# Sparse layers: slot rows weighted and added onto the stream in DRAM, one scatter at a time

**Profiler page.** One profiled execution on the slowest core, in us unless ns is written; L12 is line 12 of the kernel. 1 busy time (PEld: TensorE's weight loads), 2 busy tenths in 40 slices (PEclk: granted clock), 3 DMA queues, 4 the chain that ended last, 5 costly groups with the idle time before them and its releaser, 6 DMA issues. The chain is left out here.

```text
span 2574.2 us, 36290 instructions
## 1 busy us (share of the span) xinstructions
PE 2169.1 (84%) x12218; PEld 1293.4 (50%) x12219; DVE 1290.8 (50%) x2485; ACT 1078.4 (42%) x2195; POOL 645.0 (25%) x562
## 2 busy tenths in 40 slices
PE   5899999982867976999998599994958999676886
PEld 3333333351853541333334499993348999532554
DVE  5655555246136568888853300004660540355785
ACT  3424444430322631777775244442623444325111
POOL 1228888840421041000000122220002222120111
PEclk9999999995987986999999799997979999878898
DMA  2000000002640045234220766642047566300000
GB/s 67 5 1 9 14 14 14 22 26 81 207 128 1 1 152 66 34 46 56 35 34 26 263 202 202 200 145 88 1 165 265 196 197 201 121 11 1 1 1 33
DMA packets 141678, 214.34 MB, mean 83 GB/s; under 512 B 39648, under 2 KB 97692, under 8 KB 141548
## 3 DMA queue, kind: packets, MB, share of 16 engines
q1 hardware_dynamic: 131276, 186.10, 26.3%
q0 software_dynamic: 9696, 26.49, 2.7%
q10 hardware_dynamic: 576, 0.07, 0.0%
HBM read 182.00 MB, written 30.15 MB: 82 GB/s over the span
## 5 line engine op out<-in xcount | busy, mean ns | idle before, releaser
L2896 PE MATMUL experts_up_ps<-experts_rowT,experts_w 128*128 128x128 f32 x2864 | 340.4, 277 | 0.0
L2896 PEld LDWEIGHTS experts_up_ps<-experts_rowT,experts_w 128*128 128x128 f32 x2864 | 332.3, 194 | 0.2
L1828 ACT ACTIVATE heads_probs<-heads_score_ps 128x512 f32<-128x512 f32 x512 | 267.8, 602 | 141.7 <-PE heads_score_ps L1768 141.7
L1844 DVE TENSOR_REDUCE heads_part_max<-heads_shared_ps 128x2 f32<-128x1024 f32 x256 | 300.1, 1221 | 52.7 <-PE heads_shared_ps L1746 51.8
L3060 DVE TENSOR_TENSOR experts_y<-experts_down_ps,experts_b_now 128x256 f32<-128x256 f32 x78 | 33.1, 425 | 490.3 <-PE experts_down_ps L2906 490.1
L1331 POOL TENSOR_TENSOR core_xT<-core_xT,heads_probs 128x1024 f32<-128x1024 f32 (+1 forms) x112 | 264.1, 2358 | 24.7 <-ACT heads_probs L1504 11.0
L2964 ACT ACTIVATE experts_hT<-experts_up_ps,experts_b_now 128x128 f32<-128x128 f32 x624 | 208.6, 368 | 84.8 <-PE experts_up_ps L2896 66.5
L1543 DVE TENSOR_REDUCE heads_part_max<-heads_shared_ps 128x1 f32<-128x512 f32 x256 | 164.5, 686 | 146.5 <-PE heads_shared_ps L1373 146.3
L2845 POOL DMA_INDIRECT y_dram<-experts_y,experts_index x101 | 102.1, 1011 | 451.1 <-DVE experts_y L3060 407.3
L1504 ACT ACTIVATE heads_probs<-heads_score_ps 128x1024 f32<-128x1024 f32 x128 | 131.2, 1025 | 177.5 <-PE heads_score_ps L1400 176.2
L1768 PE MATMUL heads_score_ps<-heads_q,heads_k 66*128 66x512 f32 x512 | 187.8, 447 | 4.0 <-ACT heads_probs L1828 4.0
(11 more groups left out here) (564 smaller groups left out, 3228.4 us busy)
## 6 DMA issues: line engine op xcount, KB each, us to landing
experts_w<-in_L_ffn_W SPq DMA_DIRECT2D x39, 1024.0 KB, 4.6
experts_w<-in_L_ffn_w SPq DMA_DIRECT2D x39, 1024.0 KB
experts_w<-in_L_ffn_W SPq DMA_DIRECT2D x23, 512.0 KB
experts_w<-y_dram SPq DMA_DIRECT2D x20, 512.0 KB, 6.8
experts_b_now<-in_L_ffn_b SPq DMA_DIRECT2D x78, 128.0 KB
heads_q<-l_queries SPq DMA_DIRECT2D x32, 256.0 KB, 12.2
heads_k<-l_keys SPq DMA_DIRECT2D x32, 256.0 KB, 14.0
l1f_w<-in_L_ffn_W SPq DMA_DIRECT2D x8, 1024.0 KB, 10.7
```

What stands on the lines that cost most here:

```text
L1828: act.activation(probs[:, t % SLOTS_OF_PROBS, r, :], score_ps[:, i % RING, :], ACT.Exp, scale=SC).then_inc(exp_done, 1)
L1844: dve.tensor_reduce(part_max[:, g % 2, 2 * pair:2 * pair + 2, s, x], two, AX.X, ALU.max).then_inc(shared_read, 1)
L2896: done = pe.matmul(up_ps[:, f % 4, 0:SLOT], w1_sb[:, u, c, f * P:(f + 1) * P], rowT[:, u % 2, c, :], start=(c == 0), stop=(c == DC - 1))
```

**Starting point.**

| | us |
|---|---|
| time, median of 3 runs | 2579.84 (2577.67 to 2583.59) |
| span of the profiled execution | 2574.2 |
| TensorE busy | 2169.1 (84%) |
| VectorE busy | 1290.8 (50%) |
| GpSimd busy | 645.0 (25%) |
| 101 scatters on GpSimd (issue only) | 102.1, 1.011 each |
| 101 gathers on GpSimd (issue only) | 99.0, 0.980 each |
| first sparse layer, scatters | 661.6 to 742.4 |
| first sparse layer, weighted sum and statistics | 747.66 to 759.3 |
| second and third sparse layer, row turns of two slots that follow each other | 1485.03 and 1492.28 |
| third sparse layer, weighted sum and statistics | 2231.38 to 2250.15 |
| third sparse layer, DMA in it | 192 GB/s mean |

**Computes.**

```python
# L0 (one expert a token, F = 512)
for e in range(E):
    gate = jnp.where(tok2exp == e, weights, 0.0)
    h = jax.nn.gelu(xt @ W1[e]) @ W2[e]
    out = out + gate[:, None] * h
# L1, L2 (two experts a token, F = 1024)
hid = jax.nn.relu(jnp.einsum('td,edf->etf', h, W1) + b1[:, None, :])
out_e = jnp.einsum('etf,efd->etd', hid, W2) + b2[:, None, :]
moe = jnp.einsum('etd,te->td', out_e, ew)
...
x = x + moe
```

**Change tried.** The weight of each row rides in two extra columns of the gathered rows, so that rows are 258 elements long. VectorE multiplies the slot's result by it as it leaves PSUM (with two choices it first picks the weight that belongs to the slot's row). The stream is stored to DRAM after the first four weight loads, and each scatter adds onto it. Two rows of a token can meet there, so a scatter waits until the one before has landed. A gather also waits for the result of the slot that used its buffer. At the end the stream is loaded back once, 2 MB, and only the statistics are taken.

```diff
-        self.rows_dram = nc.dram_tensor("rows_dram", [T, D], F32, kind="Internal").ap()
-        self.y_dram = nc.dram_tensor("y_dram", [2 * T + SLOTS_MOST * SLOT, D], F32, kind="Internal").ap()
+        self.rows_dram = nc.dram_tensor("rows_dram", [T, D + 2], F32, kind="Internal").ap()
+        self.sum_dram = nc.dram_tensor("sum_dram", [T + P, D], F32, kind="Internal").ap()
...
-            slots(sp, body, after_first=None if beside is None else load_beside)
+            def after_first():
+                if pending is not None:
+                    sp.wait_ge(completed, NT // TILES)
+                sp.dma_start(sum_dram[0:T, :].rearrange("(t p) d -> p t d", p=P), core.x[:]).then_inc(based, 16)
+                if beside is not None:
+                    sp.wait_ge(rows_out, 16)
+                    sp.wait_ge(inverted, 1)
+                    beside.load(sp)
+
+            slots(sp, body, after_first=after_first)
+            sp.wait_ge(based, 16)
             sp.wait_ge(scattered[0], 16 * ((SLOTS + 1) // 2))
             sp.wait_ge(scattered[1], 16 * (SLOTS // 2))
             for x in range(NT // TILES):
-                for k in range(K):
-                    first = k * T + x * TILES * P
-                    sp.dma_start(back[:, x, k, :, :], y_dram[first:first + TILES * P, :].rearrange(
-                        "(t p) d -> p t d", p=P)).then_inc(returned[x][k], 16)
+                sp.dma_start(core.x[:, x * TILES:(x + 1) * TILES, :], sum_dram[x * TILES * P:(x + 1) * TILES * P, :].rearrange(
+                    "(t p) d -> p t d", p=P)).then_inc(returned[x], 16)
...
             def gather(s):
                 if s >= WB:
                     pool.wait_ge(row_turned, s - WB + 1)
+                    pool.wait_ge(y_done, s - WB + 1)
...
             def scatter(s):
                 if s == 0:
                     pool.wait_ge(indexed, 2)
+                    pool.wait_ge(based, 16)
                 pool.wait_ge(y_done, s + 1)
-                pool.indirect_dma_start(y_dram, bass.IndirectOffsetOnAxis(index[:, 1, s:s + 1], 0),
-                                        y_sb[:, s % 2, :], None).then_inc(scattered[s % 2], 16)
+                if s:
+                    pool.wait_ge(scattered[(s - 1) % 2], 16 * ((s - 1) // 2 + 1))
+                pool.indirect_dma_start(sum_dram, bass.IndirectOffsetOnAxis(index[:, 1, s:s + 1], 0),
+                                        y_sb[:, s % 2, :], None, compute_op=ALU.add).then_inc(scattered[s % 2], 16)
...
+            if pending is not None:
+                for s in range(NT // TILES):
+                    add_pending(s)
 
             def body(s, u, i):
                 if has_bias:
                     dve.wait_ge(b2_loaded[u], 16 * (i + 1))
                 if not (isinstance(s, int) and s < 2):
                     dve.wait_ge(scattered[u % 2], 16 * (2 * i + u // 2))
+                dve.wait_ge(gathered[u], 16 * (i + 1))
+                gain_of = row_sb[:, u, D:D + 1]
+                if K == 2:
+                    dve.tensor_tensor(weight[:, u % 2, 0:1], row_sb[:, u, D:D + 1], by_choice[:, 0, bass.ds(s, 1)],
+                                      ALU.mult).then_inc(half_weight, 1)
+                    dve.tensor_tensor(weight[:, u % 2, 1:2], row_sb[:, u, D + 1:D + 2], by_choice[:, 1, bass.ds(s, 1)],
+                                      ALU.mult).then_inc(half_weight, 1)
+                    dve.wait_ge(half_weight, 2 * (s + 1))
+                    dve.tensor_tensor(weight[:, u % 2, 0:1], weight[:, u % 2, 0:1], weight[:, u % 2, 1:2], ALU.add).then_inc(chosen_by, 1)
+                    gain_of = weight[:, u % 2, 0:1]
                 dve.wait_ge(down_done, s + 1)
                 if has_bias:
                     dve.tensor_tensor(y_sb[:, u % 2, :], down_ps[:, u % 2, 0:D], b2_now[:, u, :],
-                                      ALU.add).then_inc(y_done, 1)
+                                      ALU.add).then_inc(plain_done, 1)
+                    dve.wait_ge(plain_done, s + 1)
+                    dve.wait_ge(chosen_by, s + 1)
+                    dve.tensor_scalar(y_sb[:, u % 2, :], y_sb[:, u % 2, :], gain_of, None, ALU.mult).then_inc(y_done, 1)
                 else:
-                    dve.tensor_copy(y_sb[:, u % 2, :], down_ps[:, u % 2, 0:D]).then_inc(y_done, 1)
-                if pending is not None and isinstance(s, int) and s < NT // TILES:
-                    add_pending(s)
+                    dve.tensor_scalar(y_sb[:, u % 2, :], down_ps[:, u % 2, 0:D], gain_of, None,
+                                      ALU.mult).then_inc(y_done, 1)
...
             for x in range(NT // TILES):
-                for k in range(K):
-                    dve.wait_ge(returned[x][k], 16)
-                    if k:
-                        dve.wait_ge(combined, TILES * (K * x + k))
-                    for y in range(TILES):
-                        t = x * TILES + y
-                        dve.scalar_tensor_tensor(out=core.x[:, t, :], in0=back[:, x, k, y, :],
-                                                 scalar=routing.top[:, k, t:t + 1], in1=core.x[:, t, :],
-                                                 op0=ALU.mult, op1=ALU.add).then_inc(combined, 1)
...
+                dve.wait_ge(returned[x], 16)
+                for t in range(x * TILES, (x + 1) * TILES):
                     dve.bn_stats(core.stats[:, t, :], core.x[:, t, :]).then_inc(counted, 1)
```

More of the change, by code:

```diff
@@ L209, in hat_of @@
         def hat_of(t):
-            return rows_out[:, t, :] if same else hat[:, t % HATS, :]
+            return rows_out[:, t, 0:D] if same else hat[:, t % HATS, :]
         @block.sync
@@ L262, in _ @@
                 for t in range(NT):
-                    dve.tensor_scalar(rows_out[:, t, :], source[:, t, :], mean[:, t:t + 1], rstd[:, t:t + 1],
+                    dve.tensor_scalar(rows_out[:, t, 0:D], source[:, t, :], mean[:, t:t + 1], rstd[:, t:t + 1],
                                       ALU.subtract, ALU.mult).then_inc(rows_done, 1)
@@ L2684, in sparse_experts @@
     has_bias = b1 is not None
-    rows_dram, y_dram = core.rows_dram, core.y_dram
+    rows_dram, sum_dram = core.rows_dram, core.sum_dram
     with Stage(nc, name) as st:
@@ L2704, in sparse_experts @@
         lane = st.sb("lane", [P, P])
-        trash = st.sb("trash", [P, SLOTS])
+        trash = st.sb("trash", [P, 1])
         slot_lane = st.sb("slot_lane", [P, SLOTS])
@@ L2711, in sparse_experts @@
         found = st.sb("found", [P, SLOTS])
-        empty, second_choice = st.sb("empty", [P, SLOTS]), st.sb("second_choice", [P, SLOTS])
+        empty = st.sb("empty", [P, SLOTS])
+        by_choice = st.sb("by_choice", [P, 2, SLOTS])
+        weight = st.sb("weight", [P, 2, 2])
         goal = st.sb("goal", [P, 2, SLOTS])
@@ L2719, in sparse_experts @@
         w1_sb = st.sb("w1", [P, WB, DC, F])
-        row_sb = st.sb("row", [P, WB, D])
+        row_sb = st.sb("row", [P, WB, D + 2])
         rowT = st.sb("rowT", [P, 2, DC, SLOT])
@@ L2723, in sparse_experts @@
         y_sb = st.sb("y", [P, 2, D])
-        back = w1_sb[:].rearrange("p u c f -> p (u c f)")[:, 0:NT * K * D].rearrange(
-            "p (x k y d) -> p x k y d", k=K, y=TILES, d=D)
         rowT_ps = st.ps("rowT_ps", [P, 2, 512])
@@ L2738, in sparse_experts @@
         scattered = [st.sem("scattered_even"), st.sem("scattered_odd")]
-        returned = [[st.sem(f"returned{x}{k}") for k in range(K)] for x in range(NT // TILES)]
+        weighed, chosen_by, half_weight = st.sem("weighed"), st.sem("chosen_by"), st.sem("half_weight")
+        plain_done = st.sem("plain_done")
+        based = st.sem("based")
+        returned = [st.sem(f"returned{x}") for x in range(NT // TILES)]
         completed = st.sem("completed")
-        combined, counted = st.sem("combined"), st.sem("counted")
+        counted = st.sem("counted")
         if has_bias:
@@ L2780, in _ @@
         def _(sp):
+            sp.wait_ge(weighed, 2)
             sp.dma_start(rows_dram.rearrange("(t p) d -> p t d", p=P), rows[:]).then_inc(rows_out, 16)
@@ L2830, in _ @@
                       allow_small_or_imprecise_dtypes=True).then_inc(consts, 1)
-            pool.iota(trash[:], pattern=[[P, SLOTS]], base=2 * T + P, channel_multiplier=1,
+            pool.iota(trash[:], pattern=[[0, 1]], base=T + P, channel_multiplier=1,
                       allow_small_or_imprecise_dtypes=True).then_inc(consts, 1)
@@ L2978, in after @@
                 dve.wait_ge(step, n)
+            for k in range(2):
+                dve.tensor_copy(rows[:, :, D + k], routing.top[:, min(k, K - 1), :]).then_inc(weighed, 1)
             if K == 2:
@@ L3039, in _ @@
                                            in1=digits[:, 1, :], op0=ALU.mult, op1=ALU.add))
-            after(dve.tensor_scalar(second_choice[:], found[:], float(T + P), float(T), ALU.is_ge, ALU.mult))
-            after(dve.tensor_tensor(goal[:, 0, :], found[:], second_choice[:], ALU.subtract))
```

(28 more changed lines are left out.)

**Outcome.** Run time stayed within half a per cent, up by 0.46%.

| | before | after |
|---|---|---|
| time, median of 20 runs, us | 2576.7 | 2585.11 |
| lowest to highest, us | 2564.06 to 2583.59 | 2578.23 to 2592.66 |
| ratio after / before (95% interval) | | 1.0046 (1.0034 to 1.0059) |
| span of the profiled execution, us | 2574.2 | 2578.7 |

A forecast was written before the change was run, and what follows sets the result against it. The prediction took TensorE to bound the kernel, with slots of 3.73 us in the first sparse layer and about 7.24 us in the others. Terms 29 - 14 - 8 gave 7 us less than 2579.84: 2572 us, range 2553 to 2625 us.

The forecast's parts named there:

- the gather's wait: In the sparse layers, a gather also waits for the row's own sum, leaving it about one slot; no cost was given.
- the gain at the layers' ends: Returned rows' loads and weighted sum: 12 us less in second and third layers each, about 5 in the first; about 29.
- slots of the other two layers: Second and third sparse layers: a 4 to 5 us adding scatter hides behind a slot of about 7.24 us.
- The link of the scatter chain: First sparse layer: scatters of 4 to 5 us exceed the 3.73 us slot, about 0.6 us on 22 slots, 14 us.
- What a scatter costs: Plain scatter's round trip about 2.4 us with quiet queues; with the addition, 4 to 5 us estimated.
- The last scatters: At each layer's end, slower last scatters cost about 1.5 us a layer, part of an 8 us term.
- The store of the stream: Stores ahead of each layer's first scatter cost about 1 us a layer, part of an 8 us term.
- The way to the other side: First sparse layer: every adding scatter takes the loaded 6.2 us, costing 54 us in place of 14; kernel near 2613 us.

**Why the prediction was wrong.**

The main cause of the 0.46% is the first sparse layer: its 22 steps from slot to slot, set by TensorE at 3.65 us, became 4.63 us, 21.6 us in all, because each scatter on GpSimd waits until the adding scatter ahead has landed, a link of 4.5 to 4.7 us in most steps. The gather behind it goes out late, and TensorE waits for its rows. The change's second wait, of the gather for the result of the slot that used its buffer, holds the steps at 4.2 us by itself: it hides behind the chain, and shows when the chain is taken out. The first layer's slots, from first result to last, in the eight kernels:

| scatters | gather waits for the row's turn only, us | gather also waits for the slot's result, us |
|---|---|---|
| plain, none waits for another | 80.3 (before the change) | 91.4 |
| plain, each waits for the one before | 88.6 | 91.2 |
| adding, none waits for another | 82.0 | 92.7 |
| adding, each waits for the one before | 103.6 | 101.9 (the changed kernel) |

In the two kernels of the first column that add, the gather waits for the weight's copy as well, which is taken early. The chain of adding scatters costs the whole 21.6 us with the gather's wait or without it; the gather's wait costs 11 us without that chain and nothing measurable beside it. Without either, the kernel took 2554.33 us, 1.0% (0.7 to 1.3%) under the kernel before. So the forecast was right about the gain at the layers' ends and took too little for the waits.

The terms, in us, gains with a minus:

| term | forecast | measured |
|---|---|---|
| from the loads back to the last statistics, three layers | -29 | -31.5 |
| last scatters before the loads, three layers | +4.5 | +11.0 |
| slots of the first layer | +14 | +21.6 |
| slots of the other two layers | 0 | +6.0 |
| stream stored ahead of the first scatter, up to the first result | +3 | +1.3 |
| sum | -7.5, rounded to -7 | +8.4 |

- The gain at the layers' ends. The forecast had 12 us in the second and the third layer and 5 us in the first. The trace gives 13.0, 12.9 and 5.6 us. This step was right.
- The link of the scatter chain. This step failed in size, and by the most: the forecast put 4 to 5 us on an adding scatter and then counted 0.6 us a slot over the first layer's slot, 14 us on 22 slots. The links were mostly 4.5 to 4.7 us, inside the 4 to 5 us, but 4.63 less 3.65 is 0.98 us, 21.6 us in all. The forecast's own middle, 4.5 less 3.73 us, would have given 0.8 us and 17 us.
- What a scatter costs was taken from a quiet moment, 2.4 us from the issue to the load that waited for it. In the kernel before with the scatter's wait added, plain scatters stepped 3.25 us at the layer's end but 3.69 and 4.87 us in its middle, and the slots grew by 8.3 us. With adding scatters and the early copy the same chain made it 23.3 us (80.3 to 103.6).
- The gather's wait. The forecast named it, said that it leaves the gather about one slot, and gave it no price; this step failed too. Put alone into the kernel before, it lengthened the first layer's slots by 11.1 us (80.3 to 91.4) and the others' by 4.9 and 3.8 us, and made the kernel 0.62% slower (0.39 to 0.86%), no less than the whole change. In the changed kernel it shows in the other two layers as the 6.0 us of the table: with the gather let go sooner and nothing else changed, their slots fell back to 271.5 and 271.6 us. The four kernels without this wait have 271.5 or 271.6 us in both layers, the four with it 273.3 to 277.0 us.
- The last scatters. The forecast had 1.5 us a layer, and this failed in size. In the first layer the chain is behind when the products end, and two scatters still have to go out one after the other: 9.0 us from the last result to the loads, where it was 3.1 us. In the other two it is 5.6 and 5.7 us in place of 3.1. The term was 11.0 us.
- The store of the stream. The first layer's first result came 2.2 us later. The other two layers' starts differ by -1.2 and +0.3 us, which says nothing: in kernels that store no stream the second layer's start reads from 60.0 to 63.5 us. For the same reason it is in part luck that the sum is just the 8.4 us between the medians; the ratio gives about 12 us.
- The way to the other side that the forecast gave, 6.2 us for every adding scatter and 54 us lost, did not happen; 0.4 us more a slot than forecast, slower last scatters and the unpriced gather were enough.

The Trainium skill, page "DMA: Bandwidth & Descriptors", section "Anatomy of one DMA — SWDGE (gpsimd) path", puts about 2 us of fixed cost on a DMA that GpSimd issues, most of it the confirmation that the data has landed. The trace agrees in kind: in the first layer's quiet end, 1.5 us pass after the issue of a plain scatter (742.36 to 743.82) and 2.3 us after that of an adding one (772.24 to 774.52).

**What to carry to other kernels.**

Transfers that merely have to be finished by the end cost their issue; make each wait for the one before and they cost their whole round trip, under the load of the stage, against the time of one step. Whatever the same engine issues next is held up with them. When a change lets a buffer be read by one more user, price the later refill as well: how long from the new release to the use of the refilled buffer, against the loaded round trip. And when two waits are added, taking one out tells only half: the slower of the two hides the other, so each is also measured alone.

**What the runs showed of the hardware.**

- An indirect scatter with an addition takes 1.59 us to issue on GpSimd where a plain one of the same 128 rows takes 0.99 us. The packets of that queue go from 9,696 to 19,392 over the kernel at the same 26.59 MB. Gathers share the queue and don't change: four of them made 192 packets in either kernel. So a scatter went from 48 packets to 144, three times as many. With nothing else in the queue, three plain scatters (744 to 753.5 us of the kernel before with the scatter's wait) and two adding ones (766.5 to 774.6 us of the changed kernel) read:

```profile
q0 software_dynamic: 144, 0.39, 11.6%
```

```profile
q0 software_dynamic: 288, 0.26, 27.3%
```

- The Trainium skill, page "Collectives: The Full Stack", section "The bandwidth ceiling: the fold count and why AG ≠ RS ≠ AR", says of the adding step of a collective ring that it reads two sources and needs two descriptors for each chunk. The scatters here agree in direction only: their packets tripled, and the runs don't show why.
- At the layers' ends, with nothing else to wait for, adding scatters follow each other at 4.25 to 4.56 us, plain ones at 3.15 and 3.25 us.
- A gather that is issued 4 slots ahead but only when the oldest buffer has given its last value was not in time at 3.73 us a slot, and even at 7.25 us a slot it was late now and then: in the kernel before with that wait alone TensorE waited for gathers 5 times between 1485 and 1755 us, and the slots of the second layer took 276.4 us in place of 271.5.
